# Cross-attention and mixture feed-forward on eight cores: another order, the projection in rows with a mean column, and twelve idle products

## The chip, the cores and the metric

The kernel runs on the 8 cores of one Trainium2 chip. Each core takes two of the 16 batches and holds all weights; the cores don't talk to each other. The metric is the device time of the slowest core in microseconds (us). A core has TensorE (PE, with its weight load PEld), VectorE (DVE), ScalarE (ACT), GpSimd (POOL) and SyncE (SP), which issues the transfers. Each works through its own list of instructions in order and waits for the others by semaphores.

## The reference, cut to what matters

```
x   = x + Attn(layernorm(x), ctx) @ Wc.T + bc        # 16 heads of 16, 4 groups of keys; ctx (128 x 64) is key and value
xt  = layernorm(x)
p   = softmax(xt @ w_router); w = top-4 of p over their sum
mix = sum of squares of amplitudes, over their sum    # 128 experts x 8 bases
out = sum over the chosen e of w_e * scale_e * (mix_e . (silu(xt @ w_gate) * (xt @ w_up))) @ w_down
out = out + (silu(xt @ shared_gate) * (xt @ shared_up)) @ shared_down
return x + out
```

Per batch x is 128 x 256, w_gate and w_up are 256 x 1024 (8 bases of 128), the shared ones 256 x 256, all float32.

## The kernel before, in words

One core holds two batches, n = 0 and 1, of 128 tokens each. Nothing loops at run time: each engine's list is written out by hand, and this order and the semaphores are all that sets when something runs.

Precision: q, k, y and the feed-forward weights are each split in a high part (rounded to fp32r) and a low part (the rest), so a product is three fp32r products, hi.hi, hi.lo and lo.hi. The weight columns form five pieces of 512: 0 is gate half 0, 1 up half 0, 2 gate half 1, 3 up half 1, 4 the shared ones. weight_hi(i) makes the high part of piece i (on POOL or ACT), weight_lo(i, c) the low part of one of its two row chunks on POOL (a whole piece 4 on DVE).

Head. Row statistics and centring on DVE, the reciprocal root on POOL (rsqrt), q scaled and split into q_parts (q_hi, q_lo, q_again), k likewise. TensorE opens with 18 products of constants (keep_warm, line 694, whose results nobody reads), then mean_projection (L701): the mean of Wc's rows by a product with a constant matrix. ACT copies it (evacuate_wbar), POOL subtracts it from Wc (center_projection), TensorE transposes the result (transpose_projection), ACT copies it to wcT_c. The residual without its mean (xcb: centred x plus centred bias) is made on POOL.

Attention of one batch in two halves h and units v = 2h + p: transposes of k and q (L718, L730), score products for the maxima (max_scores, L743), maxima on DVE (L1093), the transposes of q with the maxima in it (transpose_q_max, L757), their copy by ACT (evacuate_q_max), score products (scores, L772), exponentials on ACT (exps, L532), values (L791), transposes back (L799), division on DVE, transposes of the result (transpose_attn, L805), their copy by ACT.

Projection. seed_y(n) (L815) puts the transpose of xcb into the bank of y; project(n, p) (L822) adds the projection with columns of y on the partitions (y transposed, yT). ACT makes yT_hi (y_hi), DVE yT_lo (y_lo). transpose_x1(n) (L832, L833) turns both back to rows for the second layer norm's statistics (stats2_of) and the residual, which ACT writes as x1 with its mean added (weigh_attn, mean_of_residual, residual).

Feed-forward. route(n) (L844) makes the logits; the top four are found on DVE; gate, up and shared_in (all line 864, through wide) are six products of 512 columns each; a group of three takes one row chunk. The norm's scale is applied later (rstd2, half_rvar). The tanh is on ACT, the eight bases are weighed on DVE (L1205), added on POOL, the last ones of batch 1 added by TensorE itself (add_most, add_basis), and transpose_mixed, transpose_shared, down_shared and down_mixed finish.

Eight banks of PSUM are shared out by hand; bank_read names who must be done before a bank is written again.

## Time and profile before

| | |
|---|---|
| median of three runs | 52.93 us (52.89 to 53.55) |
| profiled execution | 52.83 us |
| span of the slowest core in it | 50.6 us (core 5); the others 48.9 to 50.5 |
| instructions counted | 992 |
| data moved | 4.19 MB, read from 0 to about 20 us and written at the end |

The profile is of one execution, taken on each core, and shown for the slowest. The span runs from a core's first to its last instruction; the device time has some 2.2 us around it. Busy shares are means over stages with different limits, so the chain of work that ended last and the timelines say more than they do.

### The profile page before, as it was taken

To read this page: it belongs to the slowest core of one execution; us is meant where nothing else is said; L and a number is where in the kernel's file an instruction comes from. 1 tells how busy PE (TensorE), PEld (TensorE's weight loads), DVE (VectorE), ACT (ScalarE), POOL (GpSimd) and SP (SyncE) were. 2 spreads that over 40 slices of the span, in tenths; PEclk is the share of its full clock that TensorE was granted. 3 is DMA by queue.
4 is the path that set the end of the run, shared out by engine and by line. 5 is a ranking of instruction groups with operands and counts; after the bars stand their busy time and mean duration, and the time that the engine had idled before them with its cause. 6 is when DMAs were issued, how large, how long until landed. Compare 5 with 4: busy or idle time off the path is not lost.

```text
span 50.5 us, 992 instructions; the slowest of 8 cores (48.9 to 50.6 us)
## 1 busy us (share of the span) xinstructions
PE 43.1 (85%) x281; PEld 34.3 (68%) x281; DVE 32.3 (64%) x124; ACT 28.9 (57%) x68; POOL 31.6 (62%) x43
## 2 busy tenths in 40 slices
PE   3997199986997999179999999999999999899800
PEld 3773188955874959077588896898868888699500
DVE  2986540699899294500868975790999995963020
ACT  4802803497795989999989667393226503760200
POOL 3204700953799999999992999996000599886000
PEclk9999999999999999999999999999999999999999
DMA  0436589979997992000000000000000000000302
GB/s 0 130 88 178 144 177 185 105 144 230 387 372 197 356 317 77 0 0 0 6 0 0 0 0 0 0 0 13 0 0 0 0 0 0 0 0 0 104 13 91
DMA packets 3876, 4.19 MB, mean 83 GB/s; under 512 B 800, under 2 KB 2848, under 8 KB 3872
## 3 DMA queue, kind: packets, MB, share of 16 engines
q1 hardware_dynamic: 3872, 4.14, 30.8%
q8 instruction: 2, 0.03, 0.2%
q14 instruction: 2, 0.02, 0.1%
HBM read 3.88 MB, written 0.26 MB: 82 GB/s over the span
## 4 chain that ended last, share of the span: by engine, by line
PE 74%; DVE 8%; issue 7%; ACT 5%; ACTq 0%
PE bank L864 26%; PE bank L694 8%; PE bank L791 4%; PE bank L701 4%; PE bank L772 4%; PE bank L822 4%; PE bank L743 3%; PE bank L730 3%; PE bank L940 3%; PE bank L844 2%; DVE q_parts L1093 2%; PE bank L945 2%; PE bank L832 1%; DVE qT L1080 1%; PE bank L799 1%
## 5 line engine op out<-in xcount | busy, mean ns | idle before, releaser
L370 POOL TENSOR_TENSOR w_lo<-w_all,w_hi 128x512 fp32r<-128x512 f32 x8 | 11.4, 1439 | 0.2
L864 PE MATMUL bank<-w_hi,yT_hi 128*128 128x512 f32 (+1 forms) x22 | 9.1, 414 | 0.0
L864 PE MATMUL bank<-w_lo,yT_hi 128*128 128x512 f32 (+1 forms) x22 | 8.2, 374 | 0.0
L864 PE MATMUL bank<-w_hi,yT_lo 128*128 128x512 f32 (+1 forms) x22 | 8.2, 374 | 0.0
L1093 DVE TENSOR_REDUCE q_parts<-bank 128x4 fp32r<-128x512 f32 x8 | 5.3, 683 | 1.1 <-PE bank L743 1.1
L1205 DVE SCALAR_TENSOR_TENSOR bases<-bank,coeff,gated 128x128 f32<-128x128 f32 x16 | 4.7, 341 | 0.6 <-PE bank L864 0.5
L864 PEld LDWEIGHTS bank<-w_hi,yT_lo 128*128 128x128 f32 x22 | 4.1, 188 | 0.8
L694 PE MATMUL bank<-const-bfloat16-1.0 128*128 128x256 bf16 x18 | 4.0, 418 | 0.8 <-PEq L1374 0.8
L772 PE MATMUL bank<-q_maxT,kT 128*128 128x256 f32 x16 | 3.4, 312 | 1.4 <-ACT q_maxT L521 1.4
L864 PEld LDWEIGHTS bank<-w_hi,yT_hi 128*128 128x128 f32 x22 | 4.2, 191 | 0.5
L864 PEld LDWEIGHTS bank<-w_lo,yT_hi 128*128 128x128 f32 x22 | 4.2, 189 | 0.5
L418 POOL TENSOR_TENSOR sum<-bases 128x512 f32<-128x512 f32 x1 | 1.3, 1299 | 4.9 <-DVE bases L1205 4.9
L532 ACT ACTIVATE probs<-bank 128x512 f32<-128x512 f32 x7 | 4.1, 599 | 0.2
L772 PEld LDWEIGHTS bank<-q_maxT,kT 128*128 128x128 f32 x16 | 2.3, 190 | 2.4 <-ACT q_maxT L521 2.0
L606 ACT ACTIVATE tanh_g<-bank,rstd 128x512 f32<-128x512 f32 x4 | 2.8, 688 | 1.9 <-PE bank L864 1.8
L364 POOL TENSOR_TENSOR w_hi<-w_all,const-float32-1.0 128x1024 fp32r<-128x1024 f32 x2 | 3.8, 1898 | 0.0
L694 PEld LDWEIGHTS bank<-const-bfloat16-1.0 128*128 128x128 bf16 x18 | 2.6, 147 | 1.7 <-issue 0.7
L743 PE MATMUL bank<-kT,qT 128*128 128x256 f32 x16 | 3.6, 313 | 0.0
L701 PE MATMUL bank<-wc_sb,average 128*128 128x256 f32 x4 | 2.0, 667 | 1.4 <-issue 1.4
L576 ACT ACTIVATE w_hi<-w_all 128x1024 fp32r<-128x1024 f32 x3 | 3.1, 1050 | 0.0
L352 POOL TENSOR_TENSOR wc_c<-wc_sb,wbar 128x256 f32<-128x256 f32 x2 | 1.4, 735 | 2.4 <-ACT wbar L480 2.4
L334 POOL TENSOR_TENSOR rstd<-var_eps,neg_half 128x1 f32<-128x1 f32 x2 | 1.2, 582 | 2.7 <-DVE var_eps L1050 2.7
(147 smaller groups left out, 112.6 us busy)
## 6 DMA issues: line engine op xcount, KB each, us to landing
w_all<-in_L_ffn_w_gate SPq DMA_DIRECT2D x2, 512.0 KB, 9.3
w_all<-in_L_ffn_w_up SPq DMA_DIRECT2D x2, 512.0 KB, 10.9
rows<-in_x SPq DMA_DIRECT2D x2, 128.0 KB, 3.4
wc_sb<-in_L_xattn_Wc SPq DMA_DIRECT2D x1, 256.0 KB, 4.4
w_all<-in_L_ffn_shared_w_gate SPq DMA_DIRECT2D x1, 256.0 KB, 9.6
w_all<-in_L_ffn_shared_w_up SPq DMA_DIRECT2D x1, 256.0 KB, 9.6
down_sb<-in_L_ffn_shared_w_down SPq DMA_DIRECT2D x1, 256.0 KB, 7.7
out<-out_sb SPq DMA_DIRECT2D x2, 128.0 KB, 1.7
```

Source lines behind the costliest of these rows:

```text
L364: nc.gpsimd.tensor_tensor(piece(w_hi, i), piece(w_all, i), nc.const_aps.tensor(1.0, [P, KC, W], F32), ALU.mult).then_inc(w_hi_done[i], 1)
L370: nc.gpsimd.tensor_tensor(piece(w_lo, i)[:, c, :], piece(w_all, i)[:, c, :], f32(piece(w_hi, i)[:, c, :]), ALU.subtract).then_inc(w_lo_don ...
L532: nc.scalar.activation(probs[n][v][:, :, :].rearrange("t x s -> t (x s)"), ps_score[v % 2][:, :], ACT.Exp, scale=SCORE_SCALE).then_inc(pro ...
L576: nc.scalar.activation(piece(w_hi, i), piece(w_all, i), ACT.Copy).then_inc(w_hi_done[i], 1)
L606: nc.scalar.activation(tanh_g[half][n][:, :], ffn_bank(n, "gate", half)[:, :], ACT.Tanh, scale=rstd2[n][:, 1:2]).then_inc(tanh_done[n], 1)
L694: nc.tensor.matmul(dst[:, 0:W // 2], ones[:, 0:P], ones[:, 0:W // 2], start=True, stop=True)
L701: t = nc.tensor.matmul(ps_w[:, 0:D], average[:, :], wc_sb[:, m, :], start=(m == 0), stop=(m == KC - 1))
L743: t = nc.tensor.matmul(ps_max[p][:, 2 * T * j:2 * T * (j + 1)], qT[n][:, h, 2 * p + j, :], kT[:, n, p, :, :].rearrange("r a t -> r (a t)") ...
L772: t = nc.tensor.matmul(ps_score[p][:, 2 * S * a:2 * S * (a + 1)], kT[:, n, p, a, :], q_maxT[n][:, h, 2 * p:2 * p + 2, :].rearrange("r j s ...
L864: t = nc.tensor.matmul(ffn_bank(n, what, half)[:, 0:width], l[n][:, c, :], r[:, c, col:col + width], start=(c == 0 and i == 0), stop=(c == ...
L1093: nc.vector.tensor_reduce(places[:, p, :, :, 3 * DH], ps_max[p][:, :].rearrange("s (j a t) -> s j a t", a=2, t=T), AX.X, ALU.max).then_inc ...
L1205: nc.vector.scalar_tensor_tensor(out=bases[n][:, k, :], in0=src, scalar=coeff[n][:, k:k + 1], in1=gated[half][n][:, i * I:(i + 1) * I], op ...
```

## The change

It does the following.

1. **Projection in rows.** project(n, p) is now one product with attnT as the stationary side and wcT_c as the moving one, 257 columns wide: y comes with tokens on the partitions. Column 257 of wcT_c holds minus the mean of each row of the transposed Wc, so the product yields the mean of the projection too. ACT adds this column as a bias when it copies the transposed Wc (evacuate_wcT, two copies), so Wc is centred there; mean_projection, evacuate_wbar and center_projection are gone, and DVE sums the transposed Wc (sum_projection, negate_projection_mean). DVE adds xcb to y in rows (add_projection), takes the statistics from it, and TensorE transposes it (transpose_y, two transposes). seed_y, transpose_x1, weigh_attn and residual are gone; output adds the mean and y in one instruction.
2. **The bias** is loaded as one row of 1 KB and spread over the partitions by a product (broadcast_bias); DVE adds it (add_bias), POOL no longer.
3. **Heads by halves.** A half now holds two neighbouring groups of keys rather than half of each group, so k's pair index is h instead of p.
4. **Order.** All five lists are rearranged: transposes of k first, both transposes of batch 1's q ahead of the first scores, the shared branch ahead of the routed one, up-projections later. The logits are copied without the norm's scale, which is applied in the exponential. SyncE loads the second x third, Wc after it, then gate's two pieces, the router, up's two.
5. **Weights.** weight_hi(2) goes from ACT to POOL and weight_hi(1) from POOL to ACT; the low part of piece 4 goes from DVE to POOL. q_lo is one instruction per half. Some copies and exponentials that were cut in two are whole.
6. **Idle products.** keep_warm(6) twice, ahead of max_scores(0, 0) and behind max_scores(0, 1), into a score bank not yet in use.
7. **The end.** The sum add_most is replaced by add_first_half and two more add_basis; down_mixed(0) stands behind down_shared(1).

The diff, cut to its core:

```diff
             keep_warm(18, bank[3])
             pe.wait_ge(const_made, 1)
-            mean_projection()
             transpose_k(0)
             transpose_q(0, 0)
+            transpose_k(1)
+            keep_warm(6, bank[5])
+            max_scores(0, 0)
             transpose_q(0, 1)
-            transpose_k(1)
-            max_scores(0, 0)
             max_scores(0, 1)
-            transpose_projection()
+            keep_warm(6, bank[5])
+            broadcast_bias()
+            max_scores(0, 2)
             transpose_q_max(0, 0)
...
             def project(n, p):
                 pe.wait_ge(attnT_done[n], p + 1)
-                pe.wait_ge(wcT_done, 1)
-                for c in range(KC):
-                    t = nc.tensor.matmul(ps_y[n][:, c * S:(c + 1) * S], wcT_c[:, p, c * P:(c + 1) * P], attnT[n][:, p, :],
-                                         start=False, stop=(p == 1 and c == KC - 1), skip_group_check=True)
...
+                t = nc.tensor.matmul(ps_y[n][:, 0:D + 1], attnT[n][:, p, :], wcT_c[:, p, :], start=(p == 0), stop=(p == 1))
...
-            def transpose_x1(n):
-                pe.wait_ge(y_hi_done, n + 1)
-                pe.wait_ge(y_lo_done, n + 1)
+            def transpose_y(n):
+                pe.wait_ge(y_done, n + 1)
+                pe.wait_ge(x1_mean_done, n + 1)
                 for c in range(KC):
...
+                    t = nc.tensor.transpose(ps_y[n][:, c * S:(c + 1) * S], y[n][:, c * P:(c + 1) * P], ident_f[:, :])
...
             def evacuate_wcT():
                 act.wait_ge(wcT_ps, 1)
...
+                act.wait_ge(wc_mean_done, KC)
+                for c in range(KC):
+                    nc.scalar.activation(wcT_c[:, c, 0:D], ps_w[:, c * D:(c + 1) * D], ACT.Identity,
+                                         bias=wcT_c[:, c, D:D + 1]).then_inc(wcT_done, 1)
...
+            def add_projection(n):
+                dve.wait_ge(y_ps, n + 1)
+                dve.wait_ge(xcb_done, 2)
+                nc.vector.tensor_tensor(y[n][:, :], ps_y[n][:, 0:D], xcb[n][:, :], ALU.add).then_inc(y_done, 1)
...
             def gate(n, half, c):
                 if c == 0:
                     bank_read(pe, n, "gate", half)
                     pe.wait_ge(y_hi_done, n + 1)
+                    pe.wait_ge(y_lo_done, n + 1)
```

**TensorE's list near its start.** Before (line 694 the idle products, 701 the mean of the projection, 718 k, 730 q, 743 products for the maxima, 709 the transposes of the projection, 757 those of q with its maxima):

```order
L694 MATMUL bank<-const-bfloat16-1.0 128x256 x18
L701 MATMUL bank<-wc_sb,average 128x256 x2
L718 MATMUL bank<-ident_r,k_parts 128x128 x4
L730 MATMUL bank<-ident_r,q_parts 128x128 x8
L718 MATMUL bank<-ident_r,k_parts 128x128 x4
L743 MATMUL bank<-kT,qT 128x256 x4
L709 MATMUL bank<-ident_f,wc_c 128x128 x4
L757 MATMUL bank<-ident_r,q_parts 128x128 x4
```

Of the change (632 idle products, 655 k, 667 q, 680 for the maxima, 637 the bias, 694 q with its maxima):

```order
L632 MATMUL bank<-const-bfloat16-1.0 128x256 x18
L655 MATMUL bank<-ident_r,k_parts 128x128 x4
L667 MATMUL bank<-ident_r,q_parts 128x128 x4
L655 MATMUL bank<-ident_r,k_parts 128x128 x4
L632 MATMUL bank<-const-bfloat16-1.0 128x256 x6
L680 MATMUL bank<-kT,qT 128x256 x2
L667 MATMUL bank<-ident_r,q_parts 128x128 x4
L680 MATMUL bank<-kT,qT 128x256 x2
L632 MATMUL bank<-const-bfloat16-1.0 128x256 x6
L637 MATMUL bank<-bias_row,const-float32-1.0 128x256
L680 MATMUL bank<-kT,qT 128x256 x2
L694 MATMUL bank<-ident_r,q_parts 128x128 x4
```

The mean of the projection is gone, its transposes have moved behind the first scores, and idle products and the bias stand between the products for the maxima.

**ScalarE's list across the score stretch and its end.** Before, from exps(0, 2) and (0, 3) to y_hi(0) (probs are exponentials, yT_hi is y_hi):

```order
L532 ACTIVATE probs<-bank 128x512 x2
L521 ACTIVATE q_maxT<-bank 128x512
L543 ACTIVATE valuesT<-bank 128x256
L532 ACTIVATE probs<-bank 128x512
L562 ACTIVATE router_hi<-router_sb 128x256
L576 ACTIVATE w_hi<-w_all 128x2x512
L521 ACTIVATE q_maxT<-bank 128x512
L547 ACTIVATE attnT<-bank 128x128
L532 ACTIVATE probs<-bank 128x512
L547 ACTIVATE attnT<-bank 128x128
L532 ACTIVATE probs<-bank 128x512 x2
```

Of the change, from evacuate_q_max(1, 0) to weight_hi(4):

```order
L481 ACTIVATE q_maxT<-bank 128x512
L492 ACTIVATE valuesT<-bank 128x256
L481 ACTIVATE q_maxT<-bank 128x512
L496 ACTIVATE attnT<-bank 128x128
L487 ACTIVATE probs<-bank 128x512
L496 ACTIVATE attnT<-bank 128x128
L487 ACTIVATE probs<-bank 128x512 x3
L492 ACTIVATE valuesT<-bank 128x256
L500 ACTIVATE yT_hi<-bank 128x256
L515 ACTIVATE amp_sq<-amp 128x16
L519 ACTIVATE w_hi<-w_all 128x2x512
```

The weight copy no longer stands between the copies of q, the second of which has moved ahead of all exponentials of batch 1; weight_hi(4) is the first weight copy of ACT and stands behind y_hi(0).

**GpSimd's list, the weights.** Of the change (326 and 375 the reciprocal roots, 341 q_again, 346 w_hi, 352 w_lo, 358 the router, 364 the shared down-projection):

```order
L341 TENSOR_TENSOR q_parts<-q_parts,const-float32-1.0 128x2x4x16 x2
L346 TENSOR_TENSOR w_hi<-w_all,const-float32-1.0 128x2x512 x2
L336 COPY v_ones<-ctx_sb 128x4x16
L352 TENSOR_TENSOR w_lo<-w_all,w_hi 128x512 x3
L358 TENSOR_TENSOR router_lo<-router_sb,router_hi 128x256
L352 TENSOR_TENSOR w_lo<-w_all,w_hi 128x512 x4
L375 TENSOR_TENSOR rstd<-var,neg_half 128x2
L352 TENSOR_TENSOR w_lo<-w_all,w_hi 128x512
L364 TENSOR_TENSOR down_lo<-down_sb,down_hi 128x512
L352 TENSOR_TENSOR w_lo<-w_all,w_hi 128x512
L375 TENSOR_TENSOR rstd<-var,neg_half 128x2
L352 TENSOR_TENSOR w_lo<-w_all,w_hi 128x512
```

Before, five operations on the projection and the bias stood ahead of the weights, and rsqrt2(0) (line 413 there) had five w_lo ahead of it and three behind; now seven are ahead and three behind.

## Rows read from the trace of the kernel before

**Rows 1.** The page: head; busy us (share) and instructions of each engine.
```profile
span 50.6 us, 992 instructions; the slowest of 8 cores (48.9 to 50.6 us)
...
PE 43.0 (85%) x281; PEld 34.1 (67%) x281; DVE 32.2 (64%) x124; ACT 29.0 (57%) x68; POOL 31.5 (62%) x43
```

**Rows 2.** Chain of work that ended last, core 5: start us, length us, what.
```profile
5.98 2.04 PE bank L701 x4
...
23.35 1.00 PE bank L791 x16
24.35 0.37 PE bank L815 x2
24.72 0.23 PE bank L832
...
25.17 0.12 PE bank L833
...
25.53 0.70 PE bank L864 x3
...
46.06 0.45 PE bank L928 x4
...
47.22 0.45 PE bank L945 x2
...
47.69 0.42 DVE out_sb L1225
```

**Rows 3.** Timeline of PE, core 5: start us, us, engine, line, operation [idle before].
```profile
0.78 4.00 PE L694 MATMUL bank<-const-bfloat16-1.0 128*128 128x256 bf16 x18 [0.78 <-PEq L1374]
...
7.47 1.03 PE L718 MATMUL bank<-ident_r,k_parts 128*128 128x128 f32 x4
...
11.48 0.54 PE L757 MATMUL bank<-ident_r,q_parts 128*128 128x128 f32 x4 [0.57 <-DVE q_parts L1093]
...
21.61 0.51 PE L772 MATMUL bank<-q_maxT,kT 128*128 128x256 f32 x2 [1.38 <-ACT q_maxT L521]
```

**Rows 4.** Timeline of PE, core 3, same columns.
```profile
5.42 1.10 PE L701 MATMUL bank<-wc_sb,average 128*128 128x256 f32 x4 [0.87 <-issue]
```

**Rows 5.** Timeline of ACT, core 5, the score stretch.
```profile
12.06 0.66 ACT L526 ACTIVATE q_maxT<-bank 128x256 fp32r<-128x256 f32 x2 [0.35 <-PE bank L757]
...
15.91 0.60 ACT L516 ACTIVATE qT<-bank 128x512 fp32r<-128x512 f32 x1 [0.61 <-PE bank L730]
...
20.03 1.05 ACT L576 ACTIVATE w_hi<-w_all 128x1024 fp32r<-128x1024 f32 x1
...
23.61 0.38 ACT L551 ACTIVATE yT_hi<-bank 128x256 fp32r<-128x256 f32 x1
```

**Rows 6.** Timeline of DVE, core 5.
```profile
4.99 0.32 DVE L1074 TENSOR_TENSOR q_parts<-normed,q_parts 128x128 fp32r<-128x128 f32 x1
...
17.33 0.69 DVE L1093 TENSOR_REDUCE q_parts<-bank 128x4 fp32r<-128x512 f32 x1 [0.92 <-PE bank L743]
...
27.92 1.22 DVE L1085 TENSOR_TENSOR w_lo<-w_all,w_hi 128x1024 fp32r<-128x1024 f32 x1
```

**Rows 7.** Timeline of POOL, core 5.
```profile
4.39 0.59 POOL L338 TENSOR_TENSOR k_parts<-ctx_sb,k_parts 128x64 fp32r<-128x64 f32 x2
...
15.09 1.89 POOL L364 TENSOR_TENSOR w_hi<-w_all,const-float32-1.0 128x1024 fp32r<-128x1024 f32 x1
...
28.03 4.74 POOL L370 TENSOR_TENSOR w_lo<-w_all,w_hi 128x512 fp32r<-128x512 f32 x3
```

**Rows 8.** Line 370, core 5: duration ns min/median/max, first and last start us.
```profile
L370 POOL TENSOR_TENSOR w_lo<-w_all,w_hi x8: 1277/1286/2254, 17.1 to 31.5; 128x512 fp32r<-128x512 f32 x8
```

**Rows 9.** SyncE's queue (start us, us), and DMA issues (us to landing), core 5.
```profile
9.07 0.70 SPq L311 DMA_DIRECT2D w_all<-in_L_ffn_shared_w_up  x1
...
w_all<-in_L_ffn_shared_w_up SPq DMA_DIRECT2D x1, 256.0 KB, 10.4
```

**Rows 10.** Window, core 5: busy PE, PEld, DVE, ACT, POOL; PEclk; DMA.
```profile
20.20:21.60 1.40, 0.03 (x1) 0.00 (x0) 0.47 (x3) 1.40 (x3) 1.33 (x1) 1.00 0.01 2
```

More of the change, by code:

```diff
@@ L145, in build @@
         yT_lo = two("yT_lo", [P, KC, S], F32R)
-        x1 = two("x1", [P, D])
+        y = two("y", [P, D])
         stats2 = two("stats2", [P, 6])
@@ L443, in _ @@
             q_again(1)
-            center_bias()
-            add_bias(0)
-            add_bias(1)
             weight_hi(0)
+            weight_hi(2)
+            copy_values(1)
+            weight_lo(2, 0)
             weight_lo(0, 0)
-            weight_hi(1)
+            weight_lo(0, 1)
+            split_router_lo()
+            weight_lo(2, 1)
+            weight_lo(4, 0)
+            weight_lo(4, 1)
             weight_lo(1, 0)
-            split_router_lo()
-            weight_lo(2, 0)
-            weight_lo(0, 1)
-            weight_lo(1, 1)
             rsqrt2(0)
             weight_lo(3, 0)
-            weight_lo(2, 1)
+            split_down_lo()
+            weight_lo(1, 1)
+            rsqrt2(1)
             weight_lo(3, 1)
-            split_down_lo()
-            rsqrt2(1)
+            split_shared_lo(0)
             sum_to_four(0)
@@ L874, in gate @@
                 if c == KC - 1:
-                    t.then_inc(gate_ps[n], 1)
+                    t.then_inc(gate_ps[half][n], 1)
             def up(n, half, c):
@@ L985, in _ @@
+            project(0, 1)
             scores(1, 3)
-            project(0, 1)
             values(1, 0)
+            transpose_y(0)
             values(1, 1)
-            seed_y(1)
-            transpose_x1(0)
             transpose_values(1, 0)
-            up(0, 0, 0)
+            route(0)
+            gate(0, 1, 0)
             transpose_values(1, 1)
+            transpose_attn(1, 0)
             gate(0, 0, 0)
-            transpose_attn(1, 0)
-            route(0)
             transpose_attn(1, 1)
-            gate(0, 1, 0)
@@ L999, in _ @@
             project(1, 0)
+            shared_in(0, 0)
             project(1, 1)
-            gate(0, 0, 1)
-            shared_in(0, 0)
-            transpose_x1(1)
-            transpose_chosen(0)
             shared_in(0, 1)
             gate(0, 1, 1)
+            transpose_y(1)
+            gate(0, 0, 1)
+            up(0, 0, 0)
             route(1)
+            up(0, 1, 0)
+            shared_in(1, 0)
+            transpose_chosen(0)
+            transpose_shared(0)
+            shared_in(1, 1)
@@ L1081, in evacuate_qT_first @@
                                       ps_q[0][:, 2 * S * half:2 * S * (half + 1)]).then_inc(qT_done[0][0], 1)
-            def weight_lo(i):
-                dve.wait_ge(w_hi_done[i], 1)
-                nc.vector.tensor_tensor(piece(w_lo, i), piece(w_all, i), f32(piece(w_hi, i)),
-                                        ALU.subtract).then_inc(w_lo_done[i], KC)
             def maxima(n, v):
@@ L1274, in _ @@
             evacuate_qT_first(1)
+            variance(1)
             center(1)
-            variance(1)
             maxima(0, 0)
+            q_hi(1, 0)
             maxima(0, 1)
-            q_hi(1, 0)
+            q_hi(1, 1)
             q_lo(1, 0)
-            q_hi(1, 1)
+            q_lo(1, 1)
+            add_bias(0)
+            add_bias(1)
             maxima(0, 2)
             maxima(0, 3)
-            q_lo(1, 1)
+            sum_projection()
+            negate_projection_mean()
             maxima(1, 0)
             maxima(1, 1)
+            mean_of_inputs(0)
             maxima(1, 2)
+            maxima(1, 3)
             reciprocal(0, 0)
-            maxima(1, 3)
             divide(0, 0)
@@ L1315, in _ @@
+            gate_shared(0)
+            negate_top(0)
+            y_lo(1)
+            moments2_of(1)
+            add_powers()
+            add_bases_powers()
+            guard_powers()
+            invert_powers()
+            shared_basis(0)
+            mix_powers()
+            variance2(1)
+            gate(0, 1)
             choose(0)
-            y_lo(1)
-            stats2_of(1)
-            moments2_of(1)
+            best_logits(1)
+            gate(0, 0)
+            negate_top(1)
@@ L1353, in _ @@
+            choose(1)
+            for k in range(1 * HALF_K, (1 + 1) * HALF_K):
+                basis(0, k)
+            gate(1, 0)
+            guard_sum(1)
+            invert_sum(1)
+            weigh(1)
+            for k in range(HALF_K):
+                basis(1, k)
+            gate(1, 1)
             basis(1, 4)
```

469 lines of the change are left out of this document (189 added, 280 removed).

## The prediction

> **What bounds the kernel now.** I read four views, in this order. First the page's head and its busy shares: the slowest core sets the time, with a span of 50.6 us where the fastest has 48.9, and PE is busy 85%, PEld 67%, DVE 64% [rows 1]. The profiled execution took 52.83 us, so 2.2 us lie around the span; the median of the three runs shown is 52.93. Second the chain of work that ended last [rows 2]: from 23.35 us to 47.7 it is PE on PE, so there only less TensorE work, or an earlier start of it, moves the end. Ahead of that the chain hops between engines. Last the timelines of each engine, for what those hops wait for.
>
> Three stretches come out of it on core 5. (a) Head, 0 to 12.06: eighteen idle products keep PE busy to 4.78, then it waits for Wc, makes the mean of the projection for 2.04 us [rows 2] and transposes k only at 7.47; the first maxima of q leave PE's bank by ACT at 12.06 [rows 3, 5]. (b) Scores, 12.06 to 23.61, where y_hi(0) starts on ACT [rows 5]: ACT sets the pace, and a weight copy of 1.05 us at 20.03 stands ahead of the q copy that PE waits 1.38 us for [rows 3, 5]. (c) Feed-forward, 23.61 to 47.7, PE without a gap worth naming, then 0.42 us of DVE [rows 2] and 2.5 us for the last store.
>
> **The head.** What held PE was the order: mean_projection stood first in its queue and waited for Wc. Now the transposes of k come first, and need only k_lo, which POOL has done at 4.98 [rows 7]. My walk on core 5: transposes of k(0) 4.9 to 5.5, of q(0,0) to 6.0 (its parts are ready at 5.5, as ACT normalises one more half), of k(1) to 6.5. The first score product needs k and q copied, about 6.5. Six idle products stand ahead of it. On this core the first eighteen took 4.00 us, 0.22 each, and the products of L701 took 2.04 us where core 3 needed 1.10 [rows 3, 4]: the slower of its two levels, 1.2 GHz. Six at 0.22 are 1.3 us, at 2.4 GHz 0.65; so the first score product starts at 7.2 to 7.8, and I take 7.8. Then come a product, the transposes of q(0,1), a product, six more idle ones (0.65), the bias spread over the partitions (0.45, as L945's two together [rows 2]), a product, and the transposes of the maxima at 10.35, against 11.48 before [rows 3]. DVE has its second maxima done at 9.95, so 0.4 us of the second six shows. ACT copies the result at 10.75, right behind the mean of the bias. **Head: 12.06 to 10.75, -1.3 us.** Bounds: -1.95 if PE is at 2.4 GHz throughout, 0 if the copy has to wait for one of the things newly put ahead of it (the bias row's load, its product, its mean).
>
> The Trainium skill ("TensorE: Matmul & The Clock Gate", Part 1) says that an array held busy is given its full clock and an idle one loses it. The trace agrees as far as it shows it: core 5 ran L701 at the slower level after 1.2 us of idleness, core 3 ran it at the faster one after 0.9.
>
> **The score stretch.** It took 11.55 us (12.06 to 23.61). The copy w_hi(2) leaves ACT for POOL: -0.95 (its start to the next copy's). evacuate_wcT comes in, as two copies of 128x256: +0.65. ACT had three idle gaps here, the longest 0.61 us at 15.91 [rows 5], 1.2 in all, each for a transpose or a product of PE; batch 1's q is now split with one operation of 0.32 per half [rows 6] instead of two, and both its transposes stand ahead of the first scores, so I take 1.1 of the 1.2 away. New on DVE in this stretch: add_bias twice (0.42 each, as for the 256 columns of the output [rows 2]), the sum of the projection (0.69, as one maxima [rows 6]) and four short ones, about 1.8 us. My walk has DVE at most 0.2 us late (batch 0's first division at 17.05, where PE would take it at 16.9), hidden behind two q copies on ACT. **Stretch: -0.95 + 0.65 - 1.1 = -1.4 us**, so exps(1,3) ends near 20.9. Bounds: -2.0, and +0.4 if DVE's 1.8 us all lands on the path.
>
> **The feed-forward on PE.** Leaving: one quarter of the sixteen value products, which now lies earlier (0.25 of 1.00); seed_y(1) (0.37); twice transpose_x1, four products of which the first costs 0.23 and the last 0.12, 0.57 together [rows 2]. Coming: transpose_y(1), two transposes (0.30), and two more add_basis at 0.22 (0.45 for two [rows 2]). The projection costs the same: two float32 products of 128 columns before, one of 257 now. The wide products are 22 groups before and after, 0.70 for each of 512 columns [rows 2]. A new wait: PE now stops for both halves of y, ACT 0.38 [rows 5] and then DVE 0.42, of which values(1,1) and a transpose cover all but 0.3. Sum: -0.25 - 0.37 - 1.14 + 0.30 + 0.45 + 0.3 = **-0.7**. Bounds: -1.0, and +0.6 if PE also waits for the chain copy_logits(1), exp_logits(0), choose(0), which is 1.3 us long and lies beside two groups of products, 1.4 us.
>
> **Weights, costed at nothing.** PE starts on them 3 us earlier, so their cover must be named. POOL loses five operations on the projection and the bias and starts splitting at 10.6 instead of 15.09 [rows 7]. After w_hi(0), w_hi(2), four w_lo and the router it is free at about 21.5, but w_lo(4) waits for ACT's w_hi(4), which stands behind y_hi(0): done about 22.7. Its data lands 10.4 us after its issue at 9.07, at 19.5 [rows 9], in time. From there three w_lo at 1.29 [rows 8] and rsqrt2(0), done at 27.7, and the rest ends at 33. PE wants rsqrt2(0) by about 27.9 (tanh, y_hi(1), y_lo(1) and route(1) hang on it) and the last w_lo at 33.3. The slack is some 0.3 us at both. If that cover is gone, each 0.1 us more per w_lo costs PE 0.3 us at the first place and 0.6 at the second.
>
> So the price of a w_lo matters. Its median is 1.286, the longest 2.254 [rows 8]; the long one is the first of the three from 28.03, begun right behind the start of weight_lo(4), 1.22 us on DVE at 27.92 [rows 6, 7]. The change takes this DVE instruction away, so I use 1.29. The Trainium skill ("SBUF — State Buffer", Who interferes with whom) says that a DVE instruction with two SBUF inputs and a POOL instruction that reads SBUF block each other; this trace agrees (1.286 + the rest of 1.22 is near 2.254). By that rule the ones beside yT_lo and the gates, with one input in PSUM, stay short.
>
> **The tail.** output(1) is 0.42 as before. The two stores now start 0.5 us apart instead of 1.8: +0.2, bounds 0 and +1.
>
> **Sum.** -1.3 - 1.4 - 0.7 + 0.2 = -3.2. The walk passes each hand-off at 0.05 us; I add 0.4 for hand-offs that it doesn't see (chosen), bounds 0 and 1.2. That is -2.8: 52.83 - 2.8 = 50.0, and 0.1 more against the median: **50.1 us**.
>
> **Rivals.**
> 1. *Weights late.* POOL's chain behind w_hi(4) is 0.5 to 1.5 us later than in my walk, and PE stands at route(1) and up(0,1,1). For it: 0.3 us of slack, and a w_lo of 2.254. Against: the instruction beside that one is gone. Time 50.1 + 1.0 = 51.1.
> 2. *The score stretch keeps its length.* DVE's 1.8 us and the wait for the bias push the q copies back, and of the first two terms 1.2 us remain instead of 2.7. For it: the bounds above zero. Against: 0.2 us late in the walk. Time 51.6.
> 3. *No change.* Both together, 1.0 + 1.5 us: 52.6.
> 4. *Slower: PE falls to 1.2 GHz in the score stretch.* It is sparsely busy there, and gets idle products only at its start. Every wide group run at that level costs 1.4 instead of 0.70. As 2.8 us are gained elsewhere, it decides from six groups on (4.2 us, 54.3); with eight, 55.7. Against: from 20.20 to 21.60 PE was busy 0.03 us of 1.40 at a granted clock of 1.00 [rows 10], and the wide groups that followed took 0.70. The skill's rule told above allows for such a fall; this trace has none after 9 us.
>
> **How the numbers follow.** Forecast (49.0 to 51.0) 0.61; rival 1 0.14; rival 2 0.12; rival 3 0.07; rival 4 0.06. Forecast and rivals 1 and 2 lie over 2% (about what a measurement of this kernel can tell from no change) below 52.93, that is below 51.87, but for 0.03 of rival 2: faster 0.84, same 0.10, slower 0.06. The range that holds 8 in 10 reaches from 48.9 (between the walk with PE at its full clock, 49.1, and head and scores both at their lower bounds, 48.8) to 51.8, which takes in rivals 1 and 2.
>
> **What would show it.** Head: transposes of k on PE near 5 us, those of the maxima near 10.4 on the slowest core. Scores: exps(1,3) ends near 21, and PE waits nowhere over 0.5 us for a q copy. Feed-forward: from there 23.3 us to PE's end, the first wide product near 22.5. Weights: every w_lo below 1.4, the last ending before 33.5, no PE wait behind POOL. It would be wrong if w_hi(4) ends after 23.2, if ACT waits for the mean of the bias, or if wide groups take 1.4 us.

## The result and the profile after

The changed kernel takes 53.12 us (median of 24 runs, 52.49 to 55.71), the kernel before beside it 53.55 us. The ratio of the two is 0.990, with a 95% interval of 0.986 to 0.994. Measured again later, beside the experiments, the ratio was 1.000 (0.994 to 1.007). So the change gains 0 to 1%, where 5% was forecast, and the time lies above the whole range of 48.9 to 51.8. The profiled execution took 52.52 us. Times here and below are medians of all executions; the ratios leave out the executions in which one half of the chip ran longer at a lower granted clock, or which lay over 1.5% above the fastest.

The page of the changed kernel, against [rows 1]:

```profile
span 50.7 us, 984 instructions; the slowest of 8 cores (46.8 to 50.7 us)
...
PE 44.0 (87%) x279; PEld 33.8 (67%) x279; DVE 33.5 (66%) x122; ACT 28.0 (55%) x66; POOL 28.5 (56%) x38
```

The first line holds the result. Before, the cores lay 1.7 us apart and the slowest had 50.6; now the fastest has 46.8, under every core of before, and the slowest still 50.7. The view of the cores shows two kinds, span and granted TensorE clock of each:

```profile
core 1: 50.6 us, clock 0.999
...
core 4: 47.2 us, clock 1.000
...
core 6: 46.8 us, clock 1.000
core 7: 50.7 us, clock 1.000
```

Cores 4 and 6 do what the prediction said, with something over (the walk meant a span of 47.8). The other six don't, and the slowest core sets the time. Over the 24 executions, 48 of 192 core spans were 47.5 us or less, and 82 were 50 or more; in each of the 24 the slowest core took 50.7 or more.

What sets them apart is read by laying core 6 (fast) beside core 7 (slow). TensorE's timeline on core 6, start us, length us, operation, idle time before it and who ended it:

```profile
4.86 0.50 PE L655 MATMUL bank<-ident_r,k_parts 128*128 128x128 f32 x4 [0.45 <-POOL k_parts L330]
...
6.28 0.84 PE L632 MATMUL bank<-const-bfloat16-1.0 128*128 128x256 bf16 x6
...
9.54 0.46 PE L694 MATMUL bank<-ident_r,q_parts 128*128 128x128 f32 x4
...
10.48 0.45 PE L667 MATMUL bank<-ident_r,q_parts 128*128 128x128 f32 x4
```

The same four groups on core 7:

```profile
5.74 0.72 PE L655 MATMUL bank<-ident_r,k_parts 128*128 128x128 f32 x4 [0.96 <-POOL k_parts L330]
...
7.50 1.50 PE L632 MATMUL bank<-const-bfloat16-1.0 128*128 128x256 bf16 x6
...
11.88 0.46 PE L694 MATMUL bank<-ident_r,q_parts 128*128 128x128 f32 x4
...
13.90 0.50 PE L667 MATMUL bank<-ident_r,q_parts 128*128 128x128 f32 x4 [0.92 <-issue]
```

ScalarE on core 6 (the copy of the first maxima of q, and the last exponential):

```profile
10.10 0.60 ACT L481 ACTIVATE q_maxT<-bank 128x512 fp32r<-128x512 f32 x1 [0.32 <-PE bank L694]
...
19.75 0.60 ACT L487 ACTIVATE probs<-bank 128x512 f32<-128x512 f32 x1 [0.38 <-PE bank L709]
```

And on core 7:

```profile
12.44 0.60 ACT L481 ACTIVATE q_maxT<-bank 128x512 fp32r<-128x512 f32 x1 [0.32 <-PE bank L694]
...
23.64 0.60 ACT L487 ACTIVATE probs<-bank 128x512 f32<-128x512 f32 x1 [0.39 <-PE bank L709]
```

From these and each core's last product:

| landmark (us) | core 6 | core 7 | the distance grows by |
|---|---|---|---|
| first transposes of k start | 4.86 | 5.74 | 0.88 |
| transposes of the first maxima start (L694) | 9.54 | 11.88 | 1.46 |
| transposes of q(1,1) start (second L667 group shown) | 10.48 | 13.90 | 1.08 |
| last exponential ends | 20.35 | 24.24 | 0.47 |
| TensorE's last product ends | 44.02 | 47.90 | -0.01 |

The whole 3.9 us arises before 24 us, in three pieces.

**A, 0.88: GpSimd waits for ctx.** GpSimd's timeline on core 6, then on core 7:

```profile
3.24 0.24 POOL L336 COPY v_ones<-ctx_sb 128x64 f32<-128x64 f32 x1 [1.72 <-DMA ctx_sb<-in_ctx]
3.83 0.60 POOL L326 TENSOR_TENSOR rstd<-var_eps,neg_half 128x1 f32<-128x1 f32 x1 [0.35 <-DVE var_eps L982]
...
10.47 3.75 POOL L346 TENSOR_TENSOR w_hi<-w_all,const-float32-1.0 128x1024 fp32r<-128x1024 f32 x2 [0.92 <-DMA w_all<-in_L_ffn_w_gate]
```

```profile
4.55 0.24 POOL L336 COPY v_ones<-ctx_sb 128x64 f32<-128x64 f32 x1 [3.03 <-DMA ctx_sb<-in_ctx]
4.75 0.56 POOL L326 TENSOR_TENSOR rstd<-var_eps,neg_half 128x1 f32<-128x1 f32 x1
...
11.66 3.89 POOL L346 TENSOR_TENSOR w_hi<-w_all,const-float32-1.0 128x1024 fp32r<-128x1024 f32 x2
```

The changed kernel puts copy_values(0) ahead of rsqrt(0). It waits for ctx, and the first normalisation, for which ctx is of no use, waits behind it. On core 7 var_eps had been there since 3.68 us. But k needs ctx as well, so this order is only about half of A: on the six late cores the transposes of k start 1.31 us (core 5: 1.30) after ScalarE's first use of ctx, and on the four late cores of e2, where the order is undone, 0.85 to 0.88 us after it. So some 0.45 of the 0.88 is the order, and the rest is the late transfer itself. The chain of the changed kernel names both the transfer and the copy, and has a piece of B (core 7: start us, length us, what):

```profile
1.18 3.24 DMA ctx_sb<-in_ctx
...
4.55 0.24 POOL v_ones L336
...
12.19 1.54 issue
```

**B, 1.55 (1.08 and 0.47): DVE's q_lo beside GpSimd's weight copy.** The two q_lo(1, .) of DVE, core 6, then core 7:

```profile
9.35 0.55 DVE L1000 TENSOR_TENSOR q_parts<-normed,q_parts 128x128 fp32r<-128x128 f32 x2 [0.28 <-ACT normed L467]
```

```profile
11.61 2.19 DVE L1000 TENSOR_TENSOR q_parts<-normed,q_parts 128x128 fp32r<-128x128 f32 x2 [0.38 <-ACT normed L467]
```

On core 6 the weights had not landed when q_lo ran, and GpSimd started its copy at 10.47. On core 7 everything was later, the weights were there, and the first of GpSimd's two copies (half of 3.89 us, so 11.66 to about 13.6) lay over the pair. The first of the two, begun just before the copy, kept its length; the second took 1.98 us and ended right behind the copy (all four of the kernel on core 7, ns: min/median/max):

```profile
L1000 DVE TENSOR_TENSOR q_parts<-normed,q_parts x4: 287/292/1984, 5.9 to 11.8; 128x128 fp32r<-128x128 f32 x4
```

TensorE stood 0.92 us before the transposes of q(1,1), which take this result. The other 0.47 arises after them; that it is the DVE work queued behind (xcb, the maxima) is read from the order of DVE's list and not tested by itself.

**C, 1.46: products at half rate.** Six idle products took 0.84 us on core 6 and 1.50 on core 7, 0.14 and 0.25 each; the transposes of k 0.50 and 0.72. The granted clock of core 7 reads 1.00 all through, so only the durations show this; core 1 is like it. Both had not reached the full rate when the head's products ended. Cores 0 and 2 had (0.50 for the transposes of k), stood idle for 1.15 and 1.38 us ahead of them, and fell back afterwards; there the records show it, at 0.50 from 8 to 10 us. Cores 3 and 5 stood 1.26 and 1.10 us and have no C at all: their 50.0 and 49.5 us are A and B alone.

The feed-forward is as it should be. The instructions that write w_lo on core 7 (duration in ns: min/median/max, then the first and last start):

```profile
L352 POOL TENSOR_TENSOR w_lo<-w_all,w_hi x10: 1277/1283/1298, 15.7 to 35.0; 128x512 fp32r<-128x512 f32 x10
```

None is long any more (one in [rows 8] was 2254), and no product waits for them. TensorE does wait 0.4 us for DVE's choice of the top four, on both cores. From the last exponential to the last product pass 23.66 us on core 7 and 23.67 on core 6, against 24.1 before from the matching point [rows 2, 5].

One more difference lies outside the spans: over the executions of the second measurement the slowest span was 51.0 us before and 51.3 after on average, while what lies around it shrank from 2.27 to 1.81 us. So the little that the change gained came from outside the walk.

### The profile page after: what moved, and what is told of

It is laid out like the page before. It is cut to its first block, busy times and chain, and to the rows that moved or that the text cites. A ratio compares the mean times of both kernels' runs of the same rounds, so it can differ in the third digit from the quotient of the medians.

```text
span 50.7 us, 984 instructions; the slowest of 8 cores (46.8 to 50.7 us)
## 1 busy us (share of the span) xinstructions
PE 44.0 (87%) x279; PEld 33.8 (67%) x279; DVE 33.5 (66%) x122; ACT 28.0 (55%) x66; POOL 28.5 (56%) x38
## 3 DMA queue, kind: packets, MB, share of 16 engines
HBM read 3.75 MB, written 0.26 MB: 79 GB/s over the span
## 4 chain that ended last, share of the span: by engine, by line
PE 51%; DVE 17%; ACT 9%; issue 8%; DMA 6%; POOL 2%; SPq 1%; DVEq 0%; ACTq 0%; POOLq 0%
PE bank L789 23%; DMA ctx_sb<-in_ctx 6%; DVE q_parts L1031 5%; ACT probs L487 4%; PE bank L870 3%; PE bank L632 3%; PE bank L680 2%; PE bank L728 2%; PE bank L667 2%; DVE q_parts L1000 2%; PE bank L858 2%; PE bank L875 2%; PE bank L753 2%; DVE xcb L1006 2%; PE bank L771 2%
## 5 line engine op out<-in xcount | busy, mean ns | idle before, releaser
L352 POOL TENSOR_TENSOR w_lo<-w_all,w_hi 128x512 fp32r<-128x512 f32 x10 | 12.7, 1286 | 4.4 <-ACT w_hi L519 4.4
L632 PE MATMUL bank<-const-bfloat16-1.0 128*128 128x256 bf16 x30 | 6.3, 388 | 0.8 <-PEq L1314 0.8
L632 PEld LDWEIGHTS bank<-const-bfloat16-1.0 128*128 128x128 bf16 x30 | 3.8, 135 | 2.1 <-issue 0.7
L487 ACT ACTIVATE probs<-bank 128x512 f32<-128x512 f32 x8 | 4.7, 599 | 0.5 <-PE bank L709 0.4
L476 ACT ACTIVATE qT<-bank 128x512 fp32r<-128x512 f32 x3 | 1.8, 597 | 3.9 <-PE bank L667 3.9
L667 PE MATMUL bank<-ident_r,q_parts 128*128 128x128 f32 x16 | 2.4, 287 | 0.9 <-issue 0.9
L1000 DVE TENSOR_TENSOR q_parts<-normed,q_parts 128x128 fp32r<-128x128 f32 x4 | 2.8, 714 | 0.4 <-ACT normed L467 0.4
L680 PEld LDWEIGHTS bank<-kT,qT 128*128 128x128 f32 x16 | 2.7, 217 | 0.4 <-issue 0.3
L481 ACT ACTIVATE q_maxT<-bank 128x512 fp32r<-128x512 f32 x4 | 2.4, 598 | 0.9 <-PE bank L694 0.9
```

The costliest lines, as they stand in the source:

```text
L352: nc.gpsimd.tensor_tensor(piece(w_lo, i)[:, c, :], piece(w_all, i)[:, c, :], f32(piece(w_hi, i)[:, c, :]), ALU.subtract).then_inc(w_lo_don ...
L487: nc.scalar.activation(probs[n][v][:, :, :].rearrange("t x s -> t (x s)"), ps_score[v % 2][:, :], ACT.Exp, scale=SCORE_SCALE).then_inc(pro ...
L632: nc.tensor.matmul(dst[:, 0:W // 2], ones[:, 0:P], ones[:, 0:W // 2], start=True, stop=True)
L667: t = nc.tensor.transpose(ps_q[h][:, (2 * p + j) * S:(2 * p + j + 1) * S].bitcast(F32R), q_block(n, h, p, j), ident_r[:, :])
L680: t = nc.tensor.matmul(ps_max[p][:, 2 * T * j:2 * T * (j + 1)], qT[n][:, h, 2 * p + j, :], kT[:, n, h, :, :].rearrange("r a t -> r (a t)") ...
L1000: nc.vector.tensor_tensor(q_place(n, h, 1), half_of(normed[n], h), f32(q_place(n, h, 0)), ALU.subtract).then_inc(q_lo_done[n], 2)
```

## The experiments

Theory 1: A and B hold the time, B because GpSimd's copy shuts out DVE's instruction with two SBUF inputs. The rival: the spread comes from TensorE's clock, and A and B only accompany it. e1 to e4 ran on one chip, beside the kernel before at 53.05 us; e5 to e8 on a second (53.27), e9 to e11 on a third (54.06), e12 on a fourth (53.49). So the ratios to the kernel before compare better than the times.

**e1: hold GpSimd's first weight piece until q_lo is done.**

```diff
             q_again(1)
+            pool.wait_ge(q_lo_done[1], 4)
             weight_hi(0)
```

> One more wait on GpSimd: weight_hi(0) starts only when DVE's q_lo(1, 1) is done. Nothing else moves. Theory 1 (the second q_lo of batch 1 is blocked by weight_hi(0): two q_lo took 2.2 to 2.3 us together on the six cores where GpSimd began w_hi before it, and 0.55 on cores 4 and 6, where w_hi still waited for its data): the pair takes 0.55 to 0.6 on every core, PE's gap of about 1 us before the transposes of q(1, 1) goes, and the slowest core ends 1.5 to 1.8 us earlier: 51.4 us, ratio to the kernel before 0.96. Rival (the pair is slow on those cores because they run late or at a lower clock, and GpSimd is only beside it): the pair keeps 2.2 us, a wait more on GpSimd gains nothing, 53.1 us.

Measured: 51.33 us, ratio 0.970 (0.965 to 0.976). An added wait makes the kernel 3% faster than before. GpSimd's row of core 1, then DVE's row of the same core:

```profile
12.01 3.75 POOL L346 TENSOR_TENSOR w_hi<-w_all,const-float32-1.0 128x1024 fp32r<-128x1024 f32 x2 [0.44 <-DVE q_parts L1001]
```

```profile
L1001 DVE TENSOR_TENSOR q_parts<-normed,q_parts 128x128 fp32r<-128x128 f32 x2 | 0.5, 287 | 0.3 <-ACT normed L468 0.3
```

q_lo takes 287 to 336 ns on all eight cores, where it took 1136 to 1186 on six. The transposes of k still start at 5.57 to 5.77 on five cores: A is untouched, B is gone.

**e2: move the copy of the values behind k_lo.**

```diff
-            copy_values(0)
             rsqrt(0)
             k_lo(0)
             k_lo(1)
+            copy_values(0)
```

> copy_values(0) goes behind k_lo(1) on GpSimd, as in the kernel before, so that rsqrt(0) no longer waits for the context's transfer (landed at 4.3 to 4.8 us on six cores, at 3.2 on two). Theory 1: rsqrt(0) starts at 3.8 on every core instead of 4.5 to 5.0, but k's parts still need the context, so the first transposes of k on PE move from 5.5 to 6.0 only to 5.2 to 5.6; the late cores gain 0.3 to 0.6. If their q_lo pair now comes before the data of w_hi(0) has landed (about 10.2), the collision goes too and they gain 2.0 in all; I expect that on some cores only, and 52.5 us for the slowest. Rival (the late start is the transfer itself, whatever stands behind it): no change, 53.1.

Measured: 52.21 us, ratio 0.982 (0.973 to 0.991). rsqrt(0) now starts at 3.7 to 3.95 on every core, but the transposes of k still start at 5.2 to 5.8 on the four cores where ctx came late. B stays on three (2.2 us for the pair), which took 48.6, 49.1 and 50.4 us.

**e3: both.**

> Both edits together: weight_hi(0) waits for q_lo(1, 1), and copy_values(0) stands behind k_lo(1). Theory 1: the sum of the two, no collision anywhere and 0.3 to 0.6 us less at the start: 51.0 us, ratio 0.953, and spans of the eight cores within 1.5 us of each other where they are 46.8 to 50.7 now. Rival (each only shows what the other hides): no better than the better of the two, 51.4.

Measured: 50.42 us, ratio 0.941 (0.933 to 0.949). Theory 1 holds for A and B. Yet two cores stood out, core 1 with 49.0 us and core 2 with 48.7. TensorE on core 1 of that kernel:

```profile
5.34 0.72 PE L656 MATMUL bank<-ident_r,k_parts 128*128 128x128 f32 x4 [0.56 <-POOL k_parts L330]
...
7.04 1.50 PE L633 MATMUL bank<-const-bfloat16-1.0 128*128 128x256 bf16 x6
...
9.80 0.96 PE L633 MATMUL bank<-const-bfloat16-1.0 128*128 128x256 bf16 x6
```

C alone is left there: half rate until about 10 us (the second six rise midway, at 0.16 each), at a granted clock of 1.00, and 1.6 to 1.9 us of span against core 7 of the same kernel (47.1).

**e4: the changed kernel without the twelve idle products** (both lines `keep_warm(6, bank[5])` taken out).

> The twelve idle products are taken out; all else is the changed kernel. Theory 1 puts nothing of the loss on them but their own time: on cores where the first six run at 1.2 GHz they take 1.3 us, else 0.65, and the second six 0.65, of which 0.4 shows. So 0.5 to 1.0 us less on the slowest core, 52.4 us, but then batch 1's q_lo comes earlier on every core and may slip ahead of w_hi(0)'s data, which would give 1.7 more on some. Rival (the idle products keep TensorE at 2.4 GHz): without them the products of the score stretch take twice as long on some cores, and the time is 53.5 or more.

Measured: 52.93 us, ratio 1.004 (1.000 to 1.008), between the two expectations. The fall that the rival named came: on five cores the granted clock stood at 0.50 for some 3 to 7 us between 7 and 18 us. In time it is hardly more than the products cost, since the changed kernel itself had 0.990 and 1.000.

**e5: both repairs, without the twelve.** Is that still so when q_lo is not slow?

> The kernel with both repairs (the copy of the values behind the second k_lo; GpSimd's first weight piece held until q_lo of batch 1 is done), without the twelve idle products. With them the two repairs gave 50.42 us. Theory A: TensorE's granted clock falls to 1.2 GHz only where the engine stands idle because DVE's q_lo is slow beside GpSimd; with that gone the idle products are dead weight of 1.7 us in TensorE's queue, nearly all of it in waits, and the time is 50.3. Theory B: the idle products hold the clock by themselves; without them the granted clock falls to 0.50 between 8 and 16 us on several cores, as it did with everything else left as changed, q(1, .) transposes take 0.72 in place of 0.50 for four, and the time is 51.5 to 52.3.

Measured: 52.16 us (51.1 to 52.4), beside 53.27 for before; theory B of that text, in time and in the half-rate products. Three cores took 49.6 to 50.1, two more 48.1 and 49.0. The windows of core 4 (busy PE, PEld, DVE, ACT and POOL, then the granted clock) and TensorE's timeline there:

```profile
6.00:8.00 2.00, 1.56 (x13) 1.33 (x13) 1.78 (x8) 1.20 (x4) 0.20 (x2) 0.91 0.74 104
8.00:10.00 2.00, 2.00 (x10) 1.67 (x9) 1.64 (x4) 0.99 (x3) 1.00 (x2) 0.50 0.95 300
```

```profile
7.68 0.77 PE L681 MATMUL bank<-kT,qT 128*128 128x256 f32 x2 [0.27 <-DVE qT L1022]
...
11.14 0.67 PE L695 MATMUL bank<-ident_r,q_parts 128*128 128x128 f32 x4
```

This core had run its transposes of k at 0.50 us for four, the full clock, and fell back afterwards. The same two groups take 0.48 and 0.46 at the full clock. Every product of 7 to 14 us pays; that is where 3 us of span go.

The two slowest cores, 1 and 6 (50.1 us), are of the other kind: they never reached the full rate at the start and held half rate to about 16 us, again at a recorded clock of 1.00. Core 1:

```profile
12.00:14.00 2.00, 2.00 (x13) 2.00 (x13) 0.78 (x2) 1.58 (x3) 0.65 (x1) 1.00 0.97 166
```

```profile
14.42 0.67 PE L695 MATMUL bank<-ident_r,q_parts 128*128 128x128 f32 x4
```

With the twelve, cores of this kind were at full rate by about 10 us (core 7 of e8 by about 12).

**e6: both repairs, and ctx issued from ScalarE's queue.**

```diff
-            sp.dma_start(ctx_sb[:, :, :], ctx_in.rearrange("b t d -> t b d")).then_inc(ctx_loaded, 16)
...
+            act.dma_start(ctx_sb[:, :, :], ctx_in.rearrange("b t d -> t b d")).then_inc(ctx_loaded, 16)
```

> The kernel with both repairs, and ctx issued from ScalarE's queue at the start in place of second on SyncE's. If the late landing of ctx (3.1 to 4.8 us by core) is what is left of the head, the first transposes of k start at 4.7 to 4.9 on every core in place of 4.74 to 5.66, and the slowest core gains 0.3 to 0.5: 50.0. Rival: the rows and ctx share the same 16 engines, so ctx lands no earlier or the rows land later, and the time stays at 50.4 or grows to 50.8; a rest that comes from TensorE's products at half rate (two cores held 1.50 for six idle products until 9.8 us) is not touched by it.

Measured: 50.01 us, ratio 0.933 (0.920 to 0.947), as forecast, though the ratio alone can't tell it from e3 (0.933 to 0.949). The transposes of k start at 4.8 to 5.1 everywhere, and seven of eight cores take 46.8 to 47.1. The eighth is core 3, with 48.6:

```profile
5.11 0.72 PE L657 MATMUL bank<-ident_r,k_parts 128*128 128x128 f32 x4 [0.34 <-POOL k_parts L329]
...
6.88 1.50 PE L634 MATMUL bank<-const-bfloat16-1.0 128*128 128x256 bf16 x6
```

A and B are gone and C remains alone, so C is a cost of its own: with an idle time of 0.34 us where core 7 of the changed kernel had 0.96.

**e7: the kernel before, with the twelve idle products alone.**

> The kernel before with the twelve idle products alone, six ahead of the first score product of batch 0 and six ahead of the transposes of the projection. The granted clock is 1.00 there without them, the first six push everything behind them by 0.85 and the second stand in a wait of 0.75 for DVE: 53.7 if nothing else changes. Rival: products at half rate, which three of eight cores show up to 8.5 us, end sooner with them, and the slowest core gains as much as the others lose: 53.0.

Measured: 53.58 us, ratio 1.011 (0.998 to 1.023): nothing gained. Three cores still ran the first transposes of k at half rate (1.03 us for four, 0.64 on the others); the idle products stand behind these.

**e8: the changed kernel once more, beside e5 to e7.**

> The changed kernel as it is, beside the others on one chip: 52.5 to 53.1 us, against 50.4 with both repairs. If it came out near 50.5 the repairs would have shown a chip and no mechanism.

Measured: 53.07 us, ratio 1.000. The profile divides more sharply than the first: the four cores on which ctx let the copy of the values start by 3.4 us took 46.8 to 47.2, the four with 4.5 us or later 50.7 to 51.2; nothing lies between. All of the second kind show the pair at 2.2 to 2.3 us and the first six idle products at 250 ns. Core 0, of the first kind, was at half rate too when its head products ended, but had the transposes of k ready at once:

```profile
4.74 0.72 PE L655 MATMUL bank<-ident_r,k_parts 128*128 128x128 f32 x4
...
6.21 0.85 PE L632 MATMUL bank<-const-bfloat16-1.0 128*128 128x256 bf16 x6
```

**e9: e6 with 20 idle products at the head instead of 18.**

```diff
-            keep_warm(18, bank[3])
+            keep_warm(20, bank[3])
```

> Both repairs, ctx from ScalarE's queue (that gave 50.01 us), and 20 idle products at the head in place of 18. In the profile of the 18 one core of eight still ran its products at half rate up to 10 us (180 ns for a transpose of k, 250 for an idle product) and ended at 48.6, the others at 46.8 to 47.1; its head products ended at 4.77 and the transposes of k began at 5.11. Theory: the gap behind the head products is what a core that has not risen by then is caught in; 20 products end at 5.25 on such a core, the gap is gone, no core shows idle products of 250 ns behind it, and the time is 49.5 to 49.7. Rival: the rise comes at its own time, whatever fills the queue; some core still shows 250 ns in some execution, and the time stays at 50.0, or 50.2 with the later transposes.

Measured: 49.46 us, ratio 0.916 (0.912 to 0.920), and six executions between 49.39 and 49.51. All 48 core spans lie between 46.8 and 47.5. TensorE on core 1, which started as slow as the late cores of the other kernels:

```profile
0.78 4.43 PE L634 MATMUL bank<-const-bfloat16-1.0 128*128 128x256 bf16 x20 [0.78 <-PEq L1316]
4.99 0.72 PE L657 MATMUL bank<-ident_r,k_parts 128*128 128x128 f32 x4
...
6.24 0.52 PE L657 MATMUL bank<-ident_r,k_parts 128*128 128x128 f32 x4
6.60 0.85 PE L634 MATMUL bank<-const-bfloat16-1.0 128*128 128x256 bf16 x6
```

There is no idle time between the head's products and the transposes, and the full rate comes with the second transposes of k. The profiled execution's slowest span is 47.5.

This is the kernel with the lowest median and the least spread, 8% ahead of before. That the gap is what a core gets caught in is borne out by the other profiles too. In those of the changed kernel and the ten kernels made from it, 34 cores ran the first transposes of k at half rate (0.70 us or more for four). On 17 these followed the head's products within 0.11 us, and all 17 were at full rate by about 7 us. On the other 17 TensorE had stood idle for 0.19 to 1.26 us, and 12 of them stayed at half rate until 9 us or later. The rival, a rise at its own time whatever fills the queue, does not give such a division. What decides among the 17 with a gap is open.

**e10: the changed kernel with ctx from ScalarE's queue, and nothing else.**

> The changed kernel with ctx issued from ScalarE's queue and nothing else: the copy of the values still stands ahead of the first rsqrt, the weight piece is not held. Theory: the landing of ctx is the root of both losses. It lands at 3.8 to 4.1 on every core, rsqrt(0) starts at 3.8 to 4.1 (before this edit 4.5 to 5.0 on six cores), q_lo of batch 1 comes ahead of the weight piece's landing on most cores, so few show the pair at 2.2 us, and the time is 50.3 to 51.2. Rival: the two losses are apart, and GpSimd meets q_lo whatever the head does; then most cores still show 2.2 us for the pair and the time is 52 to 52.5.

Measured: 51.76 us, ratio 0.946 (0.937 to 0.954), between the two expectations; my theory that the landing of ctx is the root of both losses falls. A is gone on all cores (rsqrt(0) at 3.7 to 4.15), B stays on four. GpSimd's second q_again and weight copy on core 3 (46.9 us), then on core 4 (48.5 us):

```profile
9.41 0.40 POOL L340 TENSOR_TENSOR q_parts<-q_parts,const-float32-1.0 128x128 fp32r<-128x128 f32 x1 [0.40 <-DVE q_parts L993]
10.96 3.75 POOL L345 TENSOR_TENSOR w_hi<-w_all,const-float32-1.0 128x1024 fp32r<-128x1024 f32 x2 [1.16 <-DMA w_all<-in_L_ffn_w_gate]
```

```profile
9.18 0.40 POOL L340 TENSOR_TENSOR q_parts<-q_parts,const-float32-1.0 128x128 fp32r<-128x128 f32 x1 [0.39 <-DVE q_parts L993]
9.54 3.84 POOL L345 TENSOR_TENSOR w_hi<-w_all,const-float32-1.0 128x1024 fp32r<-128x1024 f32 x2
```

DVE's pair takes 0.54 us on the first and 2.24 on the second. So B needs only that the weights have landed when GpSimd is done with q_again, here about 9.5 us. All ten late cores in the two profiles of the changed kernel had it; an early head leaves it to the landing. Of the edits tried only the wait of e1 takes it away on every core.

**e11: the kernel before with ctx from ScalarE's queue.**

> The kernel before with ctx issued from ScalarE's queue and nothing else. There the transposes of k stand behind the mean of the projection, which starts at 5.4 to 6.2 us; ctx (landed by 4.8 at the latest) is hidden behind it. Theory: no difference beyond 0.3 us, 53.0 to 53.3. Rival: the projection's weights, fifth in SyncE's queue before and fourth now, land 0.4 us earlier and the head shortens by as much: 52.8.

Measured: 54.26 us (four executions, 52.89 to 55.12) beside 54.06 (53.42 to 54.73) for before. That is too wide to tell the theory from its rival. In the profiled execution the mean of the projection started at 4.5 to 6.2 us, against 5.4 to 6.2 in the profile of before, so Wc did come earlier on some cores, as the rival said; no transpose of k waited for ctx, though its first use started as late as 4.6 us. The slowest span was 50.6 us, as before.

**e12: e9 without the twelve idle products.**

> The fastest kernel so far (both repairs, ctx from ScalarE's queue, 20 idle products at the head: 49.46 us, every core of every execution between 46.8 and 47.5), without the twelve idle products around the first score products. Theory: these twelve are needed by themselves; with 18 at the head and without them the repaired kernel showed half-rate score products (380 in place of 240 ns) from 7 us on in four cores of eight and took 52.16. Expected again: two or more cores at 380 ns, spans of 48 to 50, 51.3 to 52.2. Rival: what they cured was the slow start, which the 20 at the head cure too; then 49.3 to 49.6 and no product at half rate behind 8 us.

Measured: 49.63 us (49.11 to 50.26), ratio 0.933 (0.917 to 0.949). My theory falls: in the profile no product behind 8 us is at half rate, and the spans are 46.5 to 47.1. Once the head has no gap, the twelve are no longer what carries the time; the ratio can't be told from that of e9. Two of the four executions still had one or two cores at 47.9 to 48.2, with a mean granted clock of 0.96, so they may narrow the spread; four executions don't settle it.

## Why the prediction was wrong

**Right.** The order of TensorE's work and the feed-forward: 23.66 us from the last exponential to the last product, for 23.3. The 0.4 us over are as long as TensorE's wait for the top four, which the prediction had as a bound and not in its sum. The first wide product on core 6 at 22.19, for 22.5. The weights at nothing: every w_lo under 1.30, the slack enough, no product waiting. Rival 1 did not come. The two products that spread the bias took 0.69 in place of 0.45. w_hi(4) ended at 25.84 on core 7, past the limit of 23.2 that I had set, but everything else was later by as much, and it cost nothing; the same goes for the last w_lo, begun at 35.0 there, where the limit was an end by 33.5. These limits should have been distances. Where A, B and C don't strike, the head came out at 10.10 (forecast 10.75, at the slower level), the stretch at 10.25 (forecast 10.15), and the kernel at 46.8 in place of 47.8.

**The step that failed first: "Now the transposes of k come first, and need only k_lo, which POOL has done at 4.98".** 4.98 is a number of core 5, and core 5 was the best case. ScalarE's first use of ctx in the kernel before, core 5 and then core 0:

```profile
3.10 0.51 ACT L493 ACTIVATE k_parts<-ctx_sb 128x128 fp32r<-128x128 f32 x2 [0.77 <-DMA ctx_sb<-in_ctx]
```

```profile
4.73 0.51 ACT L493 ACTIVATE k_parts<-ctx_sb 128x128 fp32r<-128x128 f32 x2 [2.39 <-DMA ctx_sb<-in_ctx]
```

On five of the eight cores it started at 4.2 us or later. Before, this was covered by the mean of the projection, which held TensorE to 6.2 to 7.7 us: on all eight cores the transposes of k follow it without idle time. The change took the cover away and also put a wait for ctx ahead of rsqrt(0). My bound "0 if the copy has to wait for one of the things newly put ahead of it" named only the bias, and never asked GpSimd's queue what it had newly put ahead. The head on core 7 ended at 12.44: +0.4 in place of -1.3. Of these 1.7 us beside the forecast A is 0.88, and the rest is about C beyond the 0.65 that I had put in for it.

**The second: "split with one operation of 0.32 per half".** That is the price of q_lo with GpSimd quiet [rows 6]. The same text starts GpSimd's weight pieces at 10.6 instead of 15.09 and never asks where q_lo of batch 1 stands against them: on core 6 it was done 0.6 us before, on core 7 it lay under them. And it applied the rule of the Trainium skill ("SBUF — State Buffer", Who interferes with whom), that a DVE instruction with two SBUF inputs and a GpSimd instruction that reads SBUF block each other, only to w_lo. The trace agrees: the pair costs 2.2 us in place of 0.55, the blocked one ends right behind the copy, and e1 takes it away. With 1.55 us of path on core 7, the stretch came to 11.80 there: +0.25 in place of -1.4.

**The third: half rate priced only for the first six idle products.** I added 0.65 for them and took the full clock from there on. On cores 1 and 7 everything up to 10 us ran at half rate, 1.46 us on core 7; on cores 0 and 2 the clock fell in the same stretch. Rival 4 had named a fall but priced it in the wide groups, where none came. Of its evidence against, the granted clock of 1.00 can't exclude half rate by itself, as core 7 shows; the length of the wide groups can. The Trainium skill ("TensorE: Matmul & The Clock Gate", Part 1) says that the array's default is the gated clock and that activity lifts it; the durations here agree (0.25 us for an idle product, then 0.14), even where the granted clock reads 1.00. The prediction had read the slow L701 of core 5 as the work of 1.2 us of idleness; the other cores of that trace don't bear this out alone, as cores 4 and 6 stood 1.56 us and ran it in 1.10.

**The sum.** The forecast was made on one core, and the time is that of the slowest of eight. On a quarter of the core spans the walk was even too careful. But the causes strike by where two transfers land and by whether TensorE has reached its full rate when it stands idle, and some core of eight was hit in all 24 executions: on core 7, 3.9 us of loss stand against 3.8 of gain (50.6 to 46.8). That the time came out no slower than before is luck, and the 0.4 us around the span have a part in it.

## What to carry to other kernels

Before moving an instruction that waits for a transfer, read when that transfer lands on every core, not on the one with the page: what hides it now may be just what the change removes, and on an in-order queue it holds back all that stands behind it. When an engine gets free earlier, write down what it now runs beside; here a wait of one line, which costs GpSimd less than half a microsecond, was worth 2 to 3%. And close the gap between idle products and the first real work to the last tenth: two more products at the head made the time both lower and steady.

## What the runs showed that I had not expected

- The same 64 KB of ctx, second in its queue, let its first use start between 3.1 and 4.9 us, by core and by execution; issued first from ScalarE's queue, between 3.1 and 3.75 on every core of e6, e9, e10 and e12, but still between 3.2 and 4.6 in e11, where Wc is issued second on SyncE. So the queue alone doesn't bring it early.
- One GpSimd copy of 1.9 us stretches a DVE instruction of 0.3 us that starts under it to 1.98, while the two copies together grow only from 3.75 to between 3.84 and 3.99.
- TensorE's products ran at half rate until 10 us at a recorded granted clock of 1.00 (core 7 after; core 1 of e3), and until 16 us in e5. The mean clock of a core is no proof of its rate; the length of one idle product, 250 or 140 ns, is.
- The time around the span is not a constant: on average 2.26 to 2.28 us in the kernel before, e7 and e11; 1.78 to 1.81 in the changed kernel, e2, e4 and e10; 2.02 to 2.05 in e1, e3, e5, e6, e9 and e12, which are those with the added wait on GpSimd. e1 differs from the changed kernel by that line alone, so the line costs 0.2 us outside the span. Why is open.
